# Second norm's statistics of three groups and the gates' scaling on ScalarE, three sums over i from GpSimd to VectorE

**Profiler page.** How to read it: one execution, slowest core, us unless ns; L and a number is a source line. 1 busy time by engine, 2 the same in 40 slices (tenths; PEclk the granted TensorE clock), 3 DMA queues, 4 the chain that set the end, 5 groups by cost and what they waited for, 6 DMA issues and landing times.

```text
span 424.6 us, 6646 instructions
## 1 busy us (share of the span) xinstructions
PE 339.4 (80%) x1786; PEld 260.3 (61%) x1786; DVE 236.9 (56%) x816; ACT 123.9 (29%) x361; POOL 310.8 (73%) x397
## 2 busy tenths in 40 slices
PE   0969686687687599769999999999899899998100
PEld 0758586577586455347776767876566577876000
DVE  5998969988988856613334333344343334343044
ACT  1243022122223288712233332223323213232000
POOL 9799899799899136675877777778787778787500
PEclk9999989899969689969999999999999999999555
DMA  8999950000000000036999999999999986554669
GB/s 286 391 384 374 349 174 20 7 31 15 13 14 28 14 28 29 26 93 171 222 274 242 248 260 248 250 249 240 246 239 240 253 201 119 84 92 63 124 196 335
DMA packets 42323, 72.93 MB, mean 172 GB/s; under 512 B 4912, under 2 KB 31024, under 8 KB 42160
## 3 DMA queue, kind: packets, MB, share of 16 engines
q1 hardware_dynamic: 30000, 55.21, 38.2%
q0 software_dynamic: 12288, 17.31, 23.3%
HBM read 55.19 MB, written 17.31 MB: 171 GB/s over the span
## 4 chain that ended last, share of the span: by engine, by line
PE 54%; DMA 16%; POOL 14%; DVE 9%; issue 5%; SPq 1%; ACT 0%; DVEq 0%; POOLq 0%; ACTq 0%
PE bank L1173 14%; DMA routed_sum<-prod,slot_token 9%; PE bank L1062 9%; POOL kv L379 7%; PE bank L1192 5%; PE bank L1194 5%; PE bank L1080 5%; DMA qT<-token_rows,slot_token 4%; PE bank L984 3%; DVE prod L529 3%; PE bank L1158 3%; POOL prod L395 2%; PE bank L985 2%; PE bank L986 2%; DMA kT<-routed_sum 2%
## 5 line engine op out<-in xcount | busy, mean ns | idle before, releaser
L476 POOL DMA_INDIRECT routed_sum<-prod,slot_token x64 | 101.5, 1585 | 35.1 <-DVE prod L761 10.5
L1173 PE MATMUL bank<-w_sb,xn 128*128 128x352 f32 x256 | 87.9, 467 | 0.3 <-ACT xn L925 0.3
L463 POOL DMA_INDIRECT qT<-token_rows,slot_token x64 | 68.0, 1063 | 20.2 <-issue 13.4
L1173 PEld LDWEIGHTS bank<-w_sb,xn 128*128 128x128 f32 x256 | 49.4, 194 | 28.8 <-issue 13.2
L379 POOL TENSOR_TENSOR kv<-kT 128x256 f32<-128x256 f32 (+1 forms) x128 | 62.8, 521 | 3.0 <-PE bank L986 3.0
L750 DVE TENSOR_TENSOR he<-ge,bank 128x176 f32<-128x176 f32 x64 | 21.6, 338 | 76.2 <-ACT ge L933 76.2
L933 ACT ACTIVATE ge<-bank 128x176 f32<-128x176 f32 x64 | 20.4, 318 | 132.9 <-PE bank L1173 132.9
L984 PE MATMUL bank<-kv,T 128*128 128x192 f32 x128 | 37.6, 378 | 26.7 <-DVE prod L529 18.8
L761 DVE TENSOR_SCALAR prod<-bank,gate 128x256 f32<-128x256 f32 x64 | 31.0, 484 | 50.1 <-PE bank L1194 35.2
L529 DVE TENSOR_TENSOR prod<-bank,qT 128x128 f32<-128x128 f32 (+1 forms) x192 | 51.4, 323 | 5.2 <-PE bank L986 3.6
L1062 PE MATMUL bank<-kT,sw_sb 128*128 128x512 f32 (+1 forms) x96 | 49.4, 619 | 0.0
(11 more groups left out here) (110 smaller groups left out, 558.7 us busy)
## 6 DMA issues: line engine op xcount, KB each, us to landing
w_sb<-in_wa SPq DMA_DIRECT2D x64, 480.0 KB, 5.2
routed_sum<-blank SPq DMA_DIRECT2D x2, 2176.0 KB, 19.6
wb_sb<-in_wb SPq DMA_DIRECT2D x64, 48.0 KB, 5.0
token_rows<-rows SPq DMA_DIRECT2D x16, 136.0 KB, 1.7
T<-in_taps SPq DMA_DIRECT2D x4, 512.0 KB, 6.9
T<-routed_sum SPq DMA_DIRECT2D x4, 512.0 KB, 5.8
kT<-routed_sum SPq DMA_DIRECT2D x4, 512.0 KB, 5.6
out<-kT SPq DMA_DIRECT2D x4, 512.0 KB, 4.2
```

Of the source, the lines that this page charges most:

```text
L463: pool.indirect_dma_start(out=xe[:, s, :], out_offset=None, in_=xf_dram, in_offset=bass.IndirectOffsetOnAxis(ap=slot_token[:, e:e + 1], ax ...
L476: pool.indirect_dma_start(out=acc_dram[i], out_offset=bass.IndirectOffsetOnAxis(ap=slot_token[:, e:e + 1], axis=0), in_=ye[:, j % YE_R, :] ...
L1173: last = pe.matmul(HH[j % 2][:, 0:2 * FI], lhsT=xeT[:, j % 2, k, :], rhs=w_sb[:, r, k * 2 * FI:(k + 1) * 2 * FI], start=k == 0, stop=k == 1)
```

**Timings so far.**

| what | value |
|---|---|
| median of 3 runs (lowest to highest) | 421.73 us (421.57 to 426.38) |
| the profiled execution, and its span | 426.67 us, 424.6 us |
| busy in the span: PE, DVE, ACT, POOL | 339.4, 236.9, 123.9, 310.8 us |
| 55 to 90 us: PE, DVE, ACT, POOL | 25.94, 30.03, 7.51, 31.32 us of 35 |
| 90 to 120 us: PE, DVE, ACT, POOL | 22.01, 27.34, 7.81, 27.64 us of 30 |
| 120 to 150 us: PE, DVE, ACT, POOL | 22.25, 25.35, 9.92, 18.00 us of 30 |
| 225 to 380 us: PE, DVE, ACT, POOL | 151.67, 58.28, 44.75, 121.41 us of 155 |

**Computes.**

```python
x = x + xattn(ctx, ctx, layernorm(x), ssm_kernel, D, head_dim=8)   # 16 heads; sum over i of conv(k_i * v_j) * q_i
xf = layernorm(x)                                                  # the second norm: mean, variance, eps 1e-5
scores = softmax(xf @ gate_w.T)                                    # 64 experts
gate_vals, idx = top_k(scores, 6)
routed = scatter_add(gate_vals * expert[idx](xf))                  # silu(xe @ w1.T) * (xe @ w3.T) @ w2.T
x = x + routed + shared_expert(xf)
```

**Modification.** The statistics of groups 0 to 2 are taken by ScalarE: an Identity pass per tile that sums into `sum2`, a copy that makes the negative mean, a Square pass per tile that sums the squared deviations into `sq2`; GpSimd divides and adds epsilon. The last group's stay on VectorE. GpSimd's `scale2` goes from its step 5 to step 8. The six gates of a tile are scaled on ScalarE at the start of the next tile's softmax. GpSimd has one head less to sum in each of groups 1 to 3, and its lists of heads are others.

```diff
-POOL_SUMS_1 = (0, 2, 4, 6, 8, 10, 12)
-POOL_SUMS = (0, 1, 3, 4, 6, 7, 9, 10, 12, 13)
+POOL_SUMS_1 = (0, 2, 5, 8, 10, 13)
+POOL_SUMS = (0, 2, 3, 5, 6, 8, 10, 12, 13)
...
             def scale2(g):
...
+                if g < GROUPS - 1:
+                    pool.wait_ge(ln2_sq, GB * (g + 1))
+                    pool.tensor_scalar(ve2[:, tiles], sq2[:, tiles], inv_l, EPS, ALU.mult, ALU.add).then_inc(ln2_var, 1)
                 pool.wait_ge(ln2_var, g + 1)
...
-                if h == 5:
+                if h == 8:
                     scale2(g - 1)
...
             def gates_of(t, j):
                 dve.wait_ge(ex_ready, t + 1)
-                dve.reciprocal(rsum[:, :], exsum[:, t % 2, :]).then_inc(rsum_ready, 1)
-                dve.wait_ge(rsum_ready, t + 1)
-                dve.tensor_scalar(rows[:, j, GATE:GATE + TOPK], ex6[:, t % 2, :], rsum[:, 0:1], None, ALU.mult
-                                  ).then_inc(gates_out, 1)
+                if later(t, 2):
+                    dve.wait_ge(gates_out, t - 1)
+                dve.reciprocal(rsum[:, t % 2:t % 2 + 1], exsum[:, t % 2, :]).then_inc(rsum_ready, 1)
...
-                if h == 3 and place == 2:
-                    stats2(g - 1)
...
+            def x2_stats(g):
+
+                for j in range(GB):
+                    t = GB * g + j
+                    act.wait_ge(x2_done, t + 1)
+                    if t > 0:
+                        act.wait_ge(ln2_sum if j else ln2_sq, t)
+                    act.activation(squares[:, :], X[:, t, :], ACT.Identity, scale=1.0,
+                                   accum_out=sum2[:, t:t + 1]).then_inc(ln2_sum, 1)
+                act.wait_ge(ln2_sum, GB * (g + 1))
+                act.activation(nm2[:, GB * g:GB * (g + 1)], sum2[:, GB * g:GB * (g + 1)], ACT.Copy, scale=-inv_l
+                               ).then_inc(ln2_mean, 1)
+                act.wait_ge(ln2_mean, g + 1)
+                for j in range(GB):
+                    t = GB * g + j
+                    act.wait_ge(ln2_sq if j else ln2_sum, t if j else t + GB)
+                    act.activation(squares[:, :], X[:, t, :], ACT.Square, bias=nm2[:, t:t + 1], scale=1.0,
+                                   accum_out=sq2[:, t:t + 1]).then_inc(ln2_sq, 1)
+
+            def gates(t):
+                act.wait_ge(rsum_ready, t + 1)
+                act.activation(rows[:, t % GB, GATE:GATE + TOPK], ex6[:, t % 2, :], ACT.Copy,
+                               scale=rsum[:, t % 2:t % 2 + 1]).then_inc(gates_out, 1)
+
             def softmax(t):
+                if t > 0:
+                    gates(t - 1)
                 act.wait_ge(index_done, t + 1)
...
+            x2_stats(0)
             for u in range(LEFT + 2):
+                if u in (3, 7):
+                    x2_stats((u + 1) // GB)
                 if 0 < u <= LEFT:
                     softmax(u - 1)
...
+                if u + 2 == B:
+                    gates(B - 1)
```

More of the change, by code:

```diff
@@ L105, in build @@
         nmr1 = sb("nmr1", [P, B])
+        sum2 = sb("sum2", [P, B])
+        sq2 = sb("sq2", [P, B])
+        squares = sb("squares", [P, L])
+        inv_l = 1.0 / L
         st2 = sb("st2", [P, GB, 6])
@@ L119, in build @@
         exsum = sb("exsum", [P, 2, 1])
-        rsum = sb("rsum", [P, 1])
+        rsum = sb("rsum", [P, 2])
         onehot = sb("onehot", [P, 2, TOPK, E], F16)
@@ L192, in build @@
         ln1_scale, ln2_scale = sem("ln1_scale"), sem("ln2_scale")
+        ln2_mean, ln2_sq = sem("ln2_mean"), sem("ln2_squares")
+        ln2_sum = sem("ln2_sum")
         g_done, u_done, th_ready, g_emptied, g_out, u_out, half_done, hs_early, silu_ready, hs_ready, z_done, z_added = [sem(n) for n in (
@@ L538, in sum_i @@
                 dve.wait_ge(y_used, n + 1)
-                if h == 0 and later(g):
+                if g > 0 and sums(n, False) == sums(H * g, False):
                     dve.wait_ge(o_tr, 2 * g)
@@ L556, in stats2 @@
                     dve.wait_ge(x2_done, GB * g + j + 1)
-                    if later(g):
-                        dve.wait_ge(ln2_aggr, GB * g)
                     dve.sem_inc(held, 1)
@@ L561, in stats2 @@
                 for j in range(GB):
-                    dve.wait_ge(ln2_stat, GB * g + j + 1)
-                    if later(g):
-                        dve.wait_ge(ln2_var, g)
+                    dve.wait_ge(ln2_stat, j + 1)
                     dve.sem_inc(held, 1)
                     dve.bn_aggr(mv2[:, j, :], st2[:, j, :]).then_inc(ln2_aggr, 1)
-                dve.wait_ge(ln2_aggr, GB * g + GB)
+                dve.wait_ge(ln2_aggr, GB)
                 dve.tensor_scalar(nm2[:, bass.ds(GB * g, GB)], mv2[:, :, 0], -1.0, None, ALU.mult)
```

**Predicted.** VectorE was taken to bound later group 1 and groups 2 and 3, GpSimd the heads after each transposition of o. Saving 7.1 us against new waits of 8.4 gave net +1.3: 422 us, range 416 to 428.

**Effect.** The edit cost 1.8% of the run time.

| what | before | after |
|---|---|---|
| median (lowest to highest), 4 runs each | 424.06 us (421.57 to 426.88) | 431.94 us (431.12 to 433.48) |
| ratio, 95% interval | | 1.018 (1.0116 to 1.0245) |
| span of the profiled execution | 424.6 us | 430.7 us |
| the three stretches (below), in all | 96.20 us | 102.40 us |

The change makes the kernel about 1.8% slower; the interval leaves open whether that is a little under or over 2%. The ratios, here and in the experiments, leave out slow executions, those over 1.5% above the fastest of their kernel, and are not the quotients of the medians beside them. In the profiles the whole loss arises while the groups 1 to 3 run. The transposition of `o` is a mark that every group has: it starts at 45.63, 75.89, 110.28 and 141.83 us before, and at 46.03, 79.12, 115.36 and 148.43 us after.

A forecast was written before the change was run, and what follows sets the result against it.

The forecast's parts named there:

- the term for the late scale: Groups 1 to 3: with scale2 three heads later, TensorE, then VectorE, wait about 1 us in each group.
- The hope that the rings of buffers between the engines would soften it: Rings between the engines may soften the forecast net loss of 1.3 us; no size given.
- The saving on VectorE: Per group, statistics 1.9 us and gates' scaling 1.5, less one sum 0.67: 2.8 us; group 1 counts about 1.5.
- The softmax behind ScalarE's passes: Groups 2 and 3: eight passes and a copy precede a waiting tile's softmax; VectorE stalls 2.7 us in each.
- The strongest way to the other side: Passes cost only about 0.45 us, the softmax is ready when VectorE comes, the saving stays: about 416 us.

**Why the prediction was wrong.**

The main cause of the slower time is the place of `scale2`, which went from GpSimd's step 5 to step 8, three heads later. The changed kernel with that one number set back took 425.14 us where the kernel before took 425.73 on the same chip; the kernel before with only that number changed took 432.33 us, a ratio of 1.019, and the whole change had 1.018.

- **The step that failed** is the term for the late scale. The prediction saw that the first tile's normalized rows would come with "hardly slack" and put the wait at about 1 us in each of three groups, 3 us in all. Measured, moving the scale from step 5 to step 8 cost 7.1 us in the changed kernel (the three stretches between the four transpositions of `o` took 102.4 us, with the scale back 95.3) and 6.9 us in the kernel before (103.1 against 96.2), so 2.3 to 2.4 us per group on average. The medians say nearly the same: 6.8 us (431.94 against 425.14) and 6.6 us (432.33 against 425.73). With 7.1 us in place of 3 the sum would have come out at 5.4 us slower, not 1.3. From the 421.73 us that the forecast was counted from, that is 427.1 us, still under the 428 at which the range ended; from the median of 424.06 us it is 429.5. So the measured 431.94 us left the range by this term and by the level (below) together.
- **Why it was sized too small.** The slack was read in one late group, where 5.7 us lay between the start of `scale2`'s power on GpSimd and the transposition of its rows on TensorE, and taken for all; in the first of the groups it was 3.4 us (55.16 to 58.54). And three heads were never put into us: counted from the transposition of `o`, this power (the variance to -1/2) came 9.5 us and then 12.7 us later in the first, 11.4 and then 16.7 us in the other two, so 3.2 and twice 5.3 us. The power, the small product and ScalarE's pass take part of those gaps themselves: 1.4 us of slack was left in the first (57.10 to 58.54), 3.7 us in the last (5.7 - 1.02 - 0.41 - 0.59), less than the delay in either. In the first group the change also brought TensorE to the rows earlier, 10.7 us after the transposition of `o` and not 12.9, so there it stood for 3.95 us (with the statistics back on VectorE and the scale left late it came after 13.1 us and stood for 1.45). In all, TensorE's wait for the rows rose from nothing to 8.7 us, 7.6 us of it at the late rows (3.95, 1.81 and 1.81).
- **Why the wait reaches the end.** TensorE and VectorE work in the order of the program. Behind the late rows on TensorE stand ranks of an older tile and the next convolutions, which did not need those rows; VectorE stood 4.74, 3.43 and 3.04 us at its first step behind them. The hope that the rings of buffers between the engines would soften it did not hold.

  That is the rule of the Trainium skill, "PSUM — Partial Sum Buffer", section "Engine vs sequencer instructions": the queues of ScalarE, VectorE and GpSimd are strictly first in, first out, and TensorE's matmuls start and complete in program order. The trace agrees: the matmuls for the ranks began at 134.32 us, right behind the late rows at 134.05, though they belong to an older tile and VectorE had made their input by 130.14 us.
- **The saving on VectorE** was forecast at 2.8 us per group, 8.4 us of work. Its busy time in the three stretches fell from 84.90 to 77.15 us, 7.75 us, so that was right in size. It bought little time: with the scale back at step 5 VectorE has nearly the same 77.54 us of work, and the stretches take 95.3 us against 96.2. That is 0.9 us gained, where the forecast, without the late scale, had 1.7 (7.1 saved less 5.4 waited). With the late scale in both kernels it is 0.7 us (103.1 against 102.4), so the late scale did not hide a larger gain.
- **The softmax behind ScalarE's passes** was forecast as a stall of 2.7 us in two groups. It was there, at 1.95 us in each. A pass was estimated at 0.65 us; the first ones came every 0.60 us, the squares every 0.63. Putting the statistics back on VectorE, with the scale left late, took that wait away and left these two groups as long as they were (36.2 and 33.2 us, against 36.2 and 33.1). What held them up then is open, as TensorE waited for the late rows only 0.94 us in the one and not at all in the other. By its sizes moving the statistics was about even there: VectorE saves 1.9 us of work and waits 1.95.
- **The level.** The forecast was counted from 421.73 us, the median of three runs that reached up to 426.38. The kernel before later had medians of 424.06 and 425.73 us, so 422 as a time was low by 2.3 to 4.0 us for that reason alone. That alone would not have left the range (424.06 + 1.3 = 425.4).
- **The strongest way to the other side**, that passes of 0.45 us would leave the softmax in time, did not come about. The side that did was slower, by a term that stood in the sum with the wrong size.

**What to carry to other kernels.**

When a step moves later in one engine's program, measure its slack in every stage where it runs: from the end of the producer to the start of the consumer, against the delay in us that the new place makes there. On an engine that works in program order the cost is not the late step alone but all that stands behind it. Work taken from a busy engine need not come back as time: here 7.75 us of it, taken from VectorE, made these stretches shorter by 0.9 us without the late step and by 0.7 us with it. When a change has several parts, run the one that only reorders by itself first: here one number carried the whole loss.

**What the runs showed of the hardware that was not expected.**

In the changed kernel TensorE's clock fell in the first of the three stretches between transpositions of `o`, after its wait for the late rows. The busy time by short stretches of the changed kernel (stretch and length, busy time and instructions of PE, PEld, DVE, ACT and POOL, then PE's granted clock, DMA share and GB/s):

```profile
57.00:60.00 3.00, 0.00 (x0) 0.00 (x0) 2.48 (x10) 0.00 (x0) 2.75 (x8) 0.99 0.83 275
60.00:62.00 2.00, 1.27 (x5) 1.27 (x6) 0.00 (x0) 0.98 (x2) 1.92 (x5) 0.50 0.03 10
62.00:64.00 2.00, 2.00 (x10) 2.00 (x9) 0.00 (x0) 0.00 (x0) 1.92 (x6) 0.50 0.00 0
64.00:66.00 2.00, 2.00 (x8) 2.00 (x8) 1.74 (x6) 0.68 (x4) 1.84 (x5) 0.50 0.00 0
66.00:68.00 2.00, 2.00 (x12) 2.00 (x11) 1.47 (x7) 0.60 (x2) 1.53 (x4) 0.81 0.01 4
```

TensorE had stood still for 3.95 us for the rows, and the clock was then granted at 0.50, 1.2 GHz, while it worked through the heads that had piled up. In the same place of the kernel before with the scale at step 8 it stood for 2.75 us, and the clock stayed at 1.00, 2.4 GHz:

```profile
60.00:62.00 2.00, 0.00 (x0) 0.00 (x0) 1.33 (x6) 0.10 (x1) 1.92 (x5) 1.00 0.01 5
62.00:64.00 2.00, 1.44 (x11) 1.45 (x11) 0.00 (x0) 0.88 (x2) 1.88 (x4) 1.00 0.00 0
64.00:66.00 2.00, 2.00 (x15) 2.00 (x14) 1.46 (x5) 0.40 (x2) 1.96 (x5) 1.00 0.00 0
```

With the statistics on VectorE and the scale still late it stood for 1.45 us, and the clock was 1.00 as well. There the rows' normalization began 13.9 us after the transposition of `o`, in the changed kernel 14.0 us, nearly the same; yet the maximum of the logits came 16.5 us after it, in the changed kernel 18.2, and the stretch took 30.2 us, in the changed kernel 33.1. In both kernels TensorE then worked without a gap through the same list: the transposition of the late rows, nine pairs of convolution matmuls and four matmuls for the logits. These are its first and last lines, of the changed kernel and then of this one:

```profile
60.73 0.69 PE L1046 MATMUL bank<-ident,rows 128*128 128x128 f32 x2 [3.95 <-ACT rows L829]
...
66.99 0.49 PE L1019 MATMUL bank<-kv,T 128*128 128x192 f32 x2
```

```profile
60.16 0.44 PE L1027 MATMUL bank<-ident,rows 128*128 128x128 f32 x2 [1.45 <-ACT rows L832]
...
63.48 0.49 PE L1000 MATMUL bank<-kv,T 128*128 128x192 f32 x2
```

The list took 6.75 us (60.73 to 67.48) in the changed kernel and 3.81 us (60.16 to 63.97) in the other, so the low clock cost TensorE 2.9 us here, as much as the stretch is longer. That these 2.9 us reach the end of the stretch is argued from the rows; no run held the clock and let the wait stand. How much of the whole loss the clock carries stays open too: with the scale moved from step 5 to step 8, TensorE's busy time in the three stretches rose by 6.3 us in the changed kernel (69.14 to 75.40) and by only 2.9 us in the kernel before (69.82 to 72.69), while the stretches grew by 7.1 and 6.9 us.

The Trainium skill, "TensorE: Matmul & The Clock Gate", section "What's actually happening", says that the gate follows how busy the engine has lately been, throttled by default and released by activity. The fall right after the longest of the three waits agrees. But the length of one wait does not decide it: in the same stretch of the kernel before, TensorE waited only 2.13 us for VectorE's products, and behind that wait the clock was granted at 0.51 from 52 to 54 us. A pair of its convolutions took 0.85 us there and 0.49 us later:

```profile
51.91 0.86 PE L984 MATMUL bank<-kv,T 128*128 128x192 f32 x2 [2.13 <-DVE prod L529]
52.56 0.85 PE L985 MATMUL bank<-kv,T 128*128 128x192 f32 x2
...
56.26 0.49 PE L986 MATMUL bank<-kv,T 128*128 128x192 f32 x2
```
